# Queries projected already transposed, their head sums taken by a product with block ones, and keys normed by GpSimd

### Which function is being tuned?

```python
def _rmsnorm(t):
    return t * jax.lax.rsqrt(jnp.mean(t * t, axis=-1, keepdims=True) + EPS)   # EPS 1e-6, over 8 columns
q = x @ Wq.T                     # x: the layernorm of x2, (128, 256)
k_raw = context @ Wk.T
v_raw = context @ Wv.T
...
q = _rmsnorm(q)
k = _rmsnorm(k)
scores = jnp.einsum('bhnd,bhmd->bhnm', q, k) * HEAD_DIM ** (-0.5)
attn = jax.nn.softmax(scores, axis=-1)
out = jnp.einsum('bhnm,bhmd->bhnd', attn, v)
...
x = x + jnp.tanh(g_ffn[0]) * _L0_ffn_ref(_layernorm(x), w1, w3, w2)            # gives x2
x = x + jnp.tanh(g_xattn[1]) * _L1_xattn_ref(_layernorm(x), ctx_2048, Wq, Wk, Wv)
```

### Which lines change?

- The query product has its operands swapped, in two halves c: the weights stand still and the transposed x2 moves, so q comes out with its columns on the partitions (qT) and no transpose follows.
- The sum over the 8 columns of a head is now across partitions. It is a product of the squares with same_head, a 128x128 matrix of 8x8 blocks of ones, loaded with the small weights (64 KB more). Epsilon is added in the same PSUM group by a product of ones with a diagonal q_eps.
- The logarithm and the exponential run on 128x128 for each half in place of 128x32 once; one multiply on VectorE gives qT.
- Keys are projected ahead of the g transposes, values behind them. The key sums move ahead of gl on VectorE. The key's 1/rms is a multiply-add and a power on GpSimd, and GpSimd scales the keys.
- The key transposes of half 0 go ahead of the transposes of x2 on TensorE, those of half 1 behind them and ahead of the query product.
- ScalarE copies the first half of the keys ahead of its part of xr2. The copies of the values go from ScalarE to VectorE. The scores now wait for both halves of the keys and for the values.

```diff
@@ GpSimd
             units(2, 1)
+            pool.wait_ge(kss_done, 1)
+            nc.gpsimd.tensor_scalar(nrv, nss, 1.0 / AD, RMS_EPS, ALU.mult, ALU.add).then_inc(krv_done, 1)
+            pool.wait_ge(krv_done, 1)
+            nc.gpsimd.tensor_tensor(nry, nrv, nhalf.broadcast_to([P, AH]), ALU.pow).then_inc(krs_done, 1)
+            pool.wait_ge(krs_done, 1)
+            pool.wait_ge(k_taken, 1)
+            pool.wait_ge(kz_zero, 1)
+            for c in range(KD):
...
+                nc.gpsimd.tensor_tensor(apart.rearrange("p j (r y) -> p j r y", r=4)[:, :, :, 0:AD],
+                                        kraw.rearrange("p (h d) -> p h d", d=AD)[:, h].rearrange("p (r j) d -> p j r d", j=4),
+                                        nry.unsqueeze(2).broadcast_to([P, AH, AD])[:, h].rearrange("p (r j) d -> p j r d", j=4),
+                                        ALU.mult).then_inc(kz_ready, 1)
             rsqrt(3, 3)
@@ ScalarE
             signs(2, 0)
+            act.wait_ge(kproj_done, 1)
+            nc.scalar.activation(ksq, ps[:, K_BANK, 0:D], ACT.Square).then_inc(ksq_done, 1)
             half = HB // 2
...
             signs(2, 1)
-            act.wait_ge(kproj_done, 1)
-            nc.scalar.activation(ksq, ps[:, K_BANK, 0:D], ACT.Square).then_inc(ksq_done, 1)
             nc.scalar.copy(kraw, ps[:, K_BANK, 0:D]).then_inc(k_taken, 1)
             nc.scalar.preload_act_table_set("natural_log_exp_and_others")
-            act.wait_ge(kss_done, 1)
-            nc.scalar.activation(nrv[0], nss[0], ACT.Ln, scale=1.0 / AD, bias=keps).then_inc(kln_done, 1)
-            act.wait_ge(kln_done, 1)
-            nc.scalar.activation(nry[0], nrv[0], ACT.Exp, scale=-0.5).then_inc(krs_done, 1)
+            keys_from(0)
             act.wait_ge(xcT_done, 2)
             nc.scalar.copy(xr2[:, 0, :], ps[:, LN2_BANKS[0], 0:P]).then_inc(xr2_act, 1)
...
-            act.wait_ge(q_done, 1)
-            nc.scalar.activation(qsq, q_at, ACT.Square).then_inc(qsq_done, 1)
-            keys_from(0)
-            act.wait_ge(qss_done, 1)
-            act.wait_ge(qeps_done, 1)
-            nc.scalar.activation(nrv[1], nss[1], ACT.Ln, scale=1.0 / AD, bias=qeps).then_inc(qln_done, 1)
-            act.wait_ge(qln_done, 1)
-            nc.scalar.activation(nry[1], nrv[1], ACT.Exp, scale=-0.5).then_inc(qrs_done, 1)
             keys_from(1)
-            act.wait_ge(qTr_done, 2)
-            nc.scalar.copy(qT[:, 1, :], ps[:, QT_BANKS[1], 0:P]).then_inc(qT_act, 1)
+            for c in range(KD):
+                act.wait_ge(q_done, c + 1)
+                nc.scalar.activation(chunk(qsq, c), q_at(c), ACT.Square).then_inc(qsq_done, 1)
+            for c in range(KD):
+                act.wait_ge(qss_done, c + 1)
+                nc.scalar.activation(chunk(q_ln, c), ps[:, QSS_BANKS[c], 0:P], ACT.Ln, scale=1.0 / AD).then_inc(qln_done, 1)
+                act.wait_ge(qln_done, c + 1)
+                nc.scalar.activation(chunk(q_rs, c), chunk(q_ln, c), ACT.Exp, scale=-0.5).then_inc(qrs_done, 1)
@@ VectorE
-            nc.vector.tensor_scalar(qeps, var[2], RMS_EPS, None, ALU.mult).then_inc(qeps_done, 1)
...
-            dve.wait_ge(qsq_done, 1)
-            nc.vector.tensor_reduce(nss[1], qsq.rearrange("p (h d) -> p h d", d=AD), AX.X, ALU.add).then_inc(qss_done, 1)
-            dve.wait_ge(qrs_done, 1)
...
-            dve.wait_ge(qTr_done, 1)
-            nc.vector.tensor_copy(qT[:, 0, :], ps[:, QT_BANKS[0], 0:P]).then_inc(qT_dve, 1)
+            nc.vector.tensor_scalar(q_eps, ident, var[2], RMS_EPS * AD * HID * D, ALU.mult, ALU.mult).then_inc(q_eps_set, 1)
+            for c in range(KD):
+                dve.wait_ge(qrs_done, c + 1)
+                nc.vector.tensor_tensor(qT[:, c, :], q_at(c), chunk(q_rs, c), ALU.mult).then_inc(qT_done, 1)
@@ TensorE
-            projection(1, V_BANK).then_inc(vproj_done, 1)
+            pe.wait_ge(sil_done, 1)
+            projection(0, K_BANK).then_inc(kproj_done, 1)
...
-            projection(0, K_BANK).then_inc(kproj_done, 1)
-            keep_warm(1, 1)
+            projection(1, V_BANK).then_inc(vproj_done, 1)
...
             last.then_inc(down_done, 1)
...
+            keep_warm(2, 1)
+            turn_keys(0)
+            keep_warm(2, 1)
+            pe.wait_ge(xc_ready, 3)
+            for k in range(KD):
+                last = nc.tensor.transpose(ps[:, LN2_BANKS[k], 0:P], xc[2][:, k * P:(k + 1) * P], ident)
+            last.then_inc(xcT_done, 1)
+            turn_keys(1)
+            pe.wait_ge(s_small, 16)
...
+                return nc.tensor.matmul(q_at(c), chunk(wq[:, k, :], c), xr2[:, k, :], start=k == 0, stop=k == KD - 1)
...
+                nc.tensor.matmul(ps[:, QSS_BANKS[c], 0:P], ones, q_eps, start=True, stop=False)
+                pe.wait_ge(qsq_done, c + 1)
+                nc.tensor.matmul(ps[:, QSS_BANKS[c], 0:P], same_head, chunk(qsq, c), start=False, stop=True).then_inc(qss_done, 1)
...
+            head_sums(0)
+            head_sums(1)
+            keep_warm(4, 4)
```

More of the change, by code:

```diff
@@ L81 @@
 SM_Q, SM_G = 0, KD * D
-SM_COLS = SM_G + KD * NE
+SM_HEADS = SM_G + KD * NE
+SM_COLS = SM_HEADS + P
 def build(nc, pack, toe_in, w1, w3, w2, wkv_in, small_in, shared_in, pairs_in, out):
@@ L112, in build @@
         gw = small[:, SM_G:SM_G + KD * NE].rearrange("p (k e) -> p k e", k=KD)
+        same_head = small[:, SM_HEADS:]
         ones = place("ones", P)
         nhalf = place("nhalf", 1)
-        keps = place("keps", 1)
         kvec = place("kvec", 3)
@@ L144, in mean @@
             return scales[:, w, 0:1]
-        qeps = place("qeps", 1)
+        q_eps = place("q_eps", P)
         ksq = place("ksq", D)
@@ L150, in build @@
         qsq = place("qsq", D)
[L151 to L154, removed]
+        q_ln = place("q_ln", D)
+        q_rs = place("q_rs", D)
+        nss = place("nss", AH)
+        nrv = place("nrv", AH)
+        nry = place("nry", AH)
         vz = place("vz", AH * 32).rearrange("p (h c) -> p h c", h=AH)
@@ L221, in build @@
         OUT_BANK, V0_BANK, V1_BANK = 4, 4, 5
-        T_BANK, SUM_BANK, K_BANK, V_BANK = 5, 6, 0, 5
+        T_BANK, SUM_BANK, K_BANK, V_BANK = 5, 6, 0, 3
         LN2_BANKS, LN3_BANK = (7, 4), 6
-        Q_BANK, QT_BANKS, KT_BANKS = 2, (4, 5), (0, 7)
+        Q_BANKS, QSS_BANKS, KT_BANKS = (2, 5), (6, 7), (0, 1)
         OV_BANKS, PV_COLS = (3, 0, 2), slice(2 * P, 3 * P)
@@ L244, in build, with q_at, chunk @@
         ffn_acc = ps[:, 4, 0:D]
-        q_at = ps[:, Q_BANK, 0:D]
+        def q_at(c):
+            return ps[:, Q_BANKS[c], 0:P]
+        def chunk(t, c):
+            return t[:, c * P:(c + 1) * P]
         gate_at = ps[:, 7, 0:NE]
@@ L290, in build @@
                                                                       sem("v_taken"), sem("vz_zero"), sem("vz_ones"))
-        kz_zero, kss_done, kln_done, krs_done, kz_ready = (sem("kz_zero"), sem("kss_done"), sem("kln_done"), sem("krs_done"),
+        kz_zero, kss_done, krv_done, krs_done, kz_ready = (sem("kz_zero"), sem("kss_done"), sem("krv_done"), sem("krs_done"),
                                                             sem("kz_ready"))
@@ L294, in build @@
         kT_done, keys_taken = sem("kT_done"), sem("keys_taken")
[L296 to L299, removed]
+        xr2_act, xr2_dve, q_done, q_eps_set = sem("xr2_act"), sem("xr2_dve"), sem("q_done"), sem("q_eps_set")
+        qsq_done = sem("qsq_done")
+        qss_done, qln_done, qrs_done, qT_done = sem("qss_done"), sem("qln_done"), sem("qrs_done"), sem("qT_done")
         pvT_last = sem("pvT_last")
@@ L349, in _ @@
             nc.gpsimd.memset(nhalf, -0.5)
-            nc.gpsimd.memset(keps, RMS_EPS)
             nc.gpsimd.memset(kvec[:, 0:1], 1.0)
@@ L386, in _ @@
             units(2, 1)
+            pool.wait_ge(kss_done, 1)
[6 more added lines that the diff above has]
+            for c in range(KD):
+                h = slice(AH // 2 * c, AH // 2 * (c + 1))
+                apart = kz[:, 4 * KZ * c:4 * KZ * (c + 1)].rearrange("p (j x) -> p j x", j=4)[:, :, 0:P]
+                nc.gpsimd.tensor_tensor(apart.rearrange("p j (r y) -> p j r y", r=4)[:, :, :, 0:AD],
+                                        kraw.rearrange("p (h d) -> p h d", d=AD)[:, h].rearrange("p (r j) d -> p j r d", j=4),
+                                        nry.unsqueeze(2).broadcast_to([P, AH, AD])[:, h].rearrange("p (r j) d -> p j r d", j=4),
+                                        ALU.mult).then_inc(kz_ready, 1)
             rsqrt(3, 3)
@@ L445, in _ @@
             signs(2, 1)
-            act.wait_ge(kproj_done, 1)
-            nc.scalar.activation(ksq, ps[:, K_BANK, 0:D], ACT.Square).then_inc(ksq_done, 1)
             nc.scalar.copy(kraw, ps[:, K_BANK, 0:D]).then_inc(k_taken, 1)
             nc.scalar.preload_act_table_set("natural_log_exp_and_others")
-            act.wait_ge(consts_set, 1)
-            act.wait_ge(kss_done, 1)
-            nc.scalar.activation(nrv[0], nss[0], ACT.Ln, scale=1.0 / AD, bias=keps).then_inc(kln_done, 1)
```

(73 more changed lines are left out.)

### Where does the old version spend its time?

The page is one execution under the profiler, slowest core; times in us unless marked ns, Lnnn a source line. Parts: engine busy times, 40 slices in busy tenths (PEclk is TensorE's granted clock), DMA queues, the critical chain, the costliest instruction groups (busy, mean ns, idle before and its releaser), DMA issues.

```text
span 77.0 us, 1438 instructions; the slowest of 8 cores (74.6 to 77.0 us)
## 1 busy us (share of the span) xinstructions
PE 68.2 (89%) x551; PEld 53.4 (69%) x551; DVE 33.7 (44%) x99; ACT 38.5 (50%) x81; POOL 9.3 (12%) x27
## 2 busy tenths in 40 slices
PE   4979279979989999869999999999999999999960
PEld 4965165678969878657687666868686868689830
DVE  0260899579385773201785454222240413152020
ACT  6043066399959959398641256150634344336100
POOL 6050700309360000000002000000000000000000
PEclk9999995699999999999999999999999999999999
DMA  0979999999999999999999720000000000000001
GB/s 9 197 145 291 248 301 296 300 326 324 341 375 316 348 333 354 333 349 329 334 311 368 282 124 15 0 0 0 9 0 0 0 0 0 0 0 0 0 0 68
DMA packets 3174, 13.53 MB, mean 176 GB/s; under 512 B 480, under 2 KB 864, under 8 KB 2400
## 3 DMA queue, kind: packets, MB, share of 16 engines
q1 hardware_dynamic: 3168, 13.45, 54.9%
HBM read 13.32 MB, written 0.13 MB: 175 GB/s over the span
## 4 chain that ended last, share of the span: by engine, by line
PE 66%; DMA 14%; SPq 4%; DVE 4%; issue 4%; ACT 4%; DVEq 0%
PE ps L985 26%; DMA wf<-in_w 14%; PE ps L1011 13%; PE ps L768 4%; PE ps L1001 3%; PE ps L841 3%; PE ps L927 3%; PE ps L915 3%; SPq L321 2%; PE ps L884 2%; PE ps L896 1%; ACT pexp L479 1%; PE ps L805 1%; PE ps L875 1%; PE ps L800 1%
## 5 line engine op out<-in xcount | busy, mean ns | idle before, releaser
L985 PE MATMUL ps<-wpair,xr 128*128 128x352 f32 x64 | 20.2, 461 | 0.0
L985 PEld LDWEIGHTS ps<-wpair,xr 128*128 128x128 f32 x64 | 11.6, 190 | 5.3
L768 PE MATMUL ps<-ones 128*128 128x128 f32 x68 | 11.1, 313 | 1.0 <-DVE ones L596 1.0
L768 PEld LDWEIGHTS ps<-ones 128*128 128x128 f32 x68 | 10.2, 227 | 1.1 <-DVE ones L596 1.0
L1011 PE MATMUL ps<-wpair,gt 128*128 128x256 f32 x44 | 10.8, 379 | 0.0
L1011 PEld LDWEIGHTS ps<-wpair,gt 128*128 128x128 f32 x44 | 8.2, 190 | 2.0
L725 DVE TENSOR_TENSOR pr<-ps,s 128x352 f32<-128x352 f32 x8 | 4.2, 525 | 10.5 <-PE ps L985 10.5
L503 ACT ACTIVATE sg<-pr,rs3sq 128x352 f32<-128x352 f32 x8 | 4.7, 588 | 8.1 <-DVE pr L725 8.1
L400 ACT ACTIVATE tern<-wf 128x682 fp32r<-128x682 f32 (+1 forms) x6 | 4.8, 796 | 5.2 <-DMA wf<-in_w 5.2
L735 DVE TENSOR_TENSOR gg<-sg,prob 128x352 f32<-128x352 f32 x8 | 4.2, 526 | 7.0 <-ACT sg L503 6.9
L513 ACT COPY gt<-ps 128x384 f32<-128x384 f32 (+1 forms) x8 | 3.6, 451 | 5.9 <-PE ps L1001 5.9
(11 more groups left out here) (145 smaller groups left out, 90.7 us busy)
## 6 DMA issues: line engine op xcount, KB each, us to landing
wpair<-in_pairs SPq DMA_DIRECT2D x6, 1088.0 KB, 24.8
wpair<-in_pairs SPq DMA_DIRECT2D x2, 960.0 KB, 20.3
wf<-in_w SPq DMA_DIRECT2D x4, 341.0 KB, 9.1
wf<-in_w SPq DMA_DIRECT2D x2, 384.0 KB, 12.0
ctxp<-in_wkv SPq DMA_DIRECT2D x1, 640.0 KB, 13.3
wshared<-in_shared SPq DMA_DIRECT2D x1, 608.0 KB, 29.9
lags<-in_lags SPq DMA_DIRECT2D x1, 576.0 KB, 6.2
small<-in_small SPq DMA_DIRECT2D x1, 272.0 KB, 15.1
```

The costliest lines, as they stand in the source:

```text
L768: nc.tensor.matmul(ps[:, bank, 0:cols].rearrange("p (r n) -> p r n", n=P), ones, ones.unsqueeze(1).broadcast_to([P, cols // P, P]), start= ...
L985: last = nc.tensor.matmul(hbank(c, w)[:, 0:HE if c == SHARED else C2], a, b, start=n == 0, stop=n == len(terms[w]) - 1)
```

### How fast was the old version?

| what | us |
|---|---|
| median of 3 runs | 78.81 (78.7 to 81.09) |
| the profiled execution's own time | 78.84 |
| its span, slowest core (core 7) | 77.0 |
| spans of the 8 cores | 74.6 to 77.0 |
| PE busy | 68.2 (89%) |
| ACT busy | 38.5 (50%) |
| DVE busy | 33.7 (44%) |
| POOL busy | 9.3 (12%) |
| one copy of 128x128 from PSUM on ACT (L456) | 0.27 |
| first product of scores (L915) begins at | 31.66 |
| first product of the experts (L985) begins at | 41.15 |

### What did the forecast say?

The prediction took a chain of short steps across engines, not DMA, to bound the kernel where the change acts. A 1.2 us gain on the queries less 0.2 us for the keys gave -1.0 us: 77.8 us, range 76.9 to 79.6.

### Faster or slower?

The kernel now needs 6.4% more time.

The kernel after took 84.28 us (median of 4 runs, 83.57 to 84.44) against 78.96 us before (78.7 to 81.09): a ratio of 1.064, 95% interval 1.039 to 1.089. It is slower. The forecast was 77.8 us.

A forecast was written before the change was run, and what follows sets the result against it.

The forecast's parts named there:

- The price of the power: GpSimd's power for the keys: up to 2 us on 32 columns, from a row of 0.55 us on one column.
- The forecast's rival case: GpSimd's power grows 0.15 us a column, about 5 us; x2 transposes 2.5 to 3 us late; 80.5 us; slower chance 0.12.
- The gain on the query chain: From transposing x2 to the scores: without reduction, transposes and copies, first scores start near 30.45 us, 1.2 us earlier.
- The steps from the transposes of x2 up to the first head sum: On TensorE and the square: from 27.01 us, half query product 28.4, square 28.7, epsilon product and head sum 29.4.
- logarithm, exponential and multiply: Query chain behind the head sum: 0.4 and 0.33 us on 128 columns, then about 0.30 us on VectorE.
- Hiding the keys' work under x2: First key half reaches TensorE close to 27.01 us, its transposes hidden or nearly so; 0.2 us charged.
- the sum for a short power: Whole change, with a power of up to 2 us: -1.2 + 0.2 = -1.0 us.

### Why was the prediction wrong?

The main cause of the measured outcome is the power on GpSimd (raising to -0.5), which forms the 1/rms of 32 key heads: it takes 5.43 us, and TensorE, which runs in program order, has the transposes of the first key half ahead of those of x2, so everything behind them waits. With the power run on 1 column in place of 32 the kernel took 0.992 of the time before, and the stage from g (the hidden layer of the feed-forward) to the scores 8.73 us in place of 14.68 (before the change 9.65).

The stage runs from VectorE's first multiply that forms g to the first score product, as a median of 8 cores. With the power on one column it took 8.73 us; with the whole power and 18 products of ones that filled TensorE's wait it took 12.47. So its 5.03 us part into three terms, each a difference of two measured kernels:

```
8.73 - 9.65   = -0.92   the query chain, with the power too short to matter
12.47 - 8.73  = +3.74   TensorE held up by the keys, at full clock
14.68 - 12.47 = +2.21   the work behind the wait at the lower clock
```

The traces place the terms. From the start of the stage to the transposes of x2 it took 5.00 us before the change, 5.00 with the power on one column and 8.74 with the filled wait, and from there to the scores 4.65, 3.73 and 3.73.

- **The price of the power: the step that failed.** The forecast took a power of up to 2 us on 32 columns, with the price of one column, 0.55 us, as the only row, so that the key transposes would be hidden, and charged 0.2 us for the keys. The trace has 5.43 us on 32 columns and 1.65 on 8: 0.157 us a column above a base of 0.4. The transposes were not hidden, and in place of the 0.2 us the keys cost 3.74 + 2.21 = 5.95 us. One column says nothing of the slope, and the likeliest case was set low in spite of it. The Trainium skill, GPSIMD Engine Reference, section 3.1, gives an ordinary two-input tensor_tensor about 2.6 cycles an element, at 1.2 GHz; by that, an estimate for 32 columns is 0.07 us above the fixed part. The trace disagrees for the power, 4.88 us more on 32 columns than on one, and the measurement decides. The slope has to be measured for the operation at hand.
- **The forecast's rival case was the right one, and its time too low.** The strongest way to the slower side was this very mechanism, 0.15 us a column and 5 us in all; it was given 80.5 us, and slower by over 2% a chance of 0.12. It had the transposes of x2 2.5 to 3 us late, and they were 3.74 us late at full clock: the first key half came about 0.5 us behind the 29.5 us that it named (8.03 us behind the start of the stage, 30.04 on the times of the kernel before), and its four transposes and a product of ones, 0.7 us, stand ahead of those of x2. And it left out the clock. On the slowest core of the changed kernel TensorE sat idle for 3.8 us, and from 30.3 us it ran at 0.50 of full speed, 1.2 GHz, until near 36 us: two transposes took 0.43 us in place of 0.22. With 18 products of ones put in the wait and nothing else changed the clock stayed at 1.00 and the stage was 2.2 us shorter. The Trainium skill, TensorE: Matmul & The Clock Gate, Part 1, says that "the default state is throttled, and activity releases the throttle"; by that rule the filled wait keeps the full clock, and both traces agree.
- **The gain on the query chain: right in kind, 0.3 us too large.** The forecast put it at 1.2 us; with the power on one column it was 0.92. The steps from the transposes of x2 up to the first head sum took 2.46 us (forecast 2.4), and logarithm, exponential and multiply 0.98 (forecast 1.03). The missing 0.3 us is four products of ones behind the head sums, which hold TensorE 0.89 us, to 31.59 us by the chain on the slowest core of that kernel, while the first half of the queries is ready at 31.23. That reading is from the trace; a kernel without those products was not run.
- **Hiding the keys' work under x2: right, within a limit.** With the power on 8 columns (1.65 us) the key transposes still fit ahead of those of x2, and the stage is the same 8.73 us as with one. The keys then cost nothing, where 0.2 us had been charged; that the sum for a short power, -1.0 us, comes so near the -0.92 measured is luck, as the two misses nearly cancel.
- **Most of the loss needs the order on TensorE and ScalarE too.** With the key transposes (TensorE) and copies (ScalarE) put behind the query part and the power left whole, the kernel took 1.006 of the time before (0.998 to 1.013). The stage took 10.39 us with the same 5.43 us of power, 0.74 more than before the change and 4.29 less than with the keys ahead.

### What carries over to other kernels?

An operation seen only on one column has no known slope; when a change widens it 32 times, the forecast must carry the slope as its main risk, and a kernel with 8 columns settles it. Work from a side engine that goes ahead of the main work in an in-order program is hidden if it comes in time (8.73 us here with a power of 0.55 or 1.65 us), and otherwise holds up everything behind it for its whole lateness; work that may be late belongs behind what does not need it. A wait on TensorE is to be priced with the clock behind it: here 3.7 us of wait brought 2.2 us more.

### What did the runs show of the hardware?

- The power of the keys' 1/rms on GpSimd took 0.55, 1.65 and 5.43 us on 128x1, 128x8 and 128x32, and the middle one lies on the straight line through the others. Other powers on one column in the same kernels took 0.55 to 0.72 us, but 37 of all 152 on one column took 1.18 to 1.20, for a reason that no run here shows. A multiply of 128x128 with a broadcast operand took 0.43 us on the same engine beside it, so one column of the power costs as much as some 47 of the multiply's (0.157 against 0.43/128 us, its fixed part counted in).
- The fall to the lower clock behind the wait, and the return, differed by core. On core 6 of the kernel after, the first four key transposes took 0.66 us, as at full clock, and the query product behind them was slow (2.05 us by the chain, in place of 1.13); on core 7 the four took 1.12 us. On core 6 the granted clock was 0.68 from 32 to 33 us and 1.00 from 33; on core 7 it was 0.50 from 35 to 36 us and 0.91 from 36 to 37. The stage so ran from 13.81 to 14.99 us, while it was the same within 0.04 us on all cores of every kernel whose TensorE did not sit idle there.
- The query product with swapped operands (eight instructions of 128 columns) took 1.13 us at full clock, just as the four of 256 columns did before.
